# Moving the subtraction that makes the third bf16 part of the rotated q and k from VectorE to GpSimd

### What does this kernel compute?

```python
x = x + attn_a(layernorm(x), Wqkv, bqkv, Wo, bo)
x = x + ffn(layernorm(x), qweight, scale, zero, bias)
x = x + attn_b(layernorm(x), wq, wk, wv, wo)
x = x + ffn(layernorm(x), qweight, scale, zero, bias)

# in attn_b; H = 32, HD = 16
q = rotary((x @ wq).reshape(b, s, H, HD), cos, sin)   # o0 = x0*c - x1*s, o1 = x0*s + x1*c
k = rotary((x @ wk).reshape(b, s, H, HD), cos, sin)
v = (x @ wv).reshape(b, s, H, HD)
scores = einsum('bqhd,bkhd->bhqk', q, k) / sqrt(HD)   # then causal mask and softmax
out = einsum('bhqk,bkhd->bqhd', softmax(scores), v) @ wo
```

### What does the change do?

The step P3 is taken out of VectorE's branch of the program and put into GpSimd's. The operands, the buffers, the semaphore and its place in PLAN stay; so GpSimd issues it where the list has it between GpSimd's other steps, and waits there for P2.

```diff
@@ gpsimd, behind R1 @@
+                elif k == "P3":
+                    u = st[1]
+                    pool.wait_ge(done["P2"], upto("P2", u))
+                    nc.gpsimd.tensor_tensor(parts[:, u % 2, 2], SH[:, u % 2], parts[:, u % 2, 1], ALU.subtract
+                                            ).then_inc(done[k], 1)
@@ vector, behind RO @@
-                elif k == "P3":
-                    u = st[1]
-                    dve.wait_ge(done["P2"], upto("P2", u))
-                    nc.vector.tensor_tensor(parts[:, u % 2, 2], SH[:, u % 2], parts[:, u % 2, 1], ALU.subtract
-                                            ).then_inc(done[k], 1)
```

### Where does the old version spend its time?

How to read it: one execution, slowest core, us unless ns; L and a number is a source line. 1 busy time by engine, 2 the same in 40 slices (tenths; PEclk the granted TensorE clock), 3 DMA queues, 4 the chain that set the end, 5 groups by cost and what they waited for, 6 DMA issues and landing times.

```text
span 262.5 us, 6355 instructions
## 1 busy us (share of the span) xinstructions
PE 251.3 (96%) x2288; PEld 210.7 (80%) x2288; DVE 227.7 (87%) x416; ACT 142.3 (54%) x237; POOL 181.8 (69%) x226
## 2 busy tenths in 40 slices
PE   6989999999989999999999999999999999999993
PEld 3867888898979897887897899888788887777683
DVE  2879888777989999998799789989999899887896
ACT  4477798635274455457352658663437475266340
POOL 3185899999997929899759697466378554563371
PEclk9999999999999999999999999999999999999999
DMA  6999940502752846466048236563535525110204
GB/s 192 314 369 387 384 118 2 120 0 62 172 130 61 181 133 164 114 145 122 2 112 201 54 109 141 124 159 86 146 100 126 124 61 123 42 42 4 81 0 160
DMA packets 29110, 33.93 MB, mean 129 GB/s; under 512 B 4056, under 2 KB 20632, under 8 KB 29080
## 3 DMA queue, kind: packets, MB, share of 16 engines
q1 hardware_dynamic: 29080, 33.54, 47.3%
HBM read 25.00 MB, written 8.39 MB: 127 GB/s over the span
## 4 chain that ended last, share of the span: by engine, by line
PE 74%; DVE 8%; POOL 7%; issue 4%; ACT 3%; DMA 2%; SPq 1%; DVEq 0%; POOLq 0%; ACTq 0%
PE psum L964 12%; PE psum L966 11%; PE psum L965 11%; PE psum L1143 9%; PE psum L1128 6%; PE psum L1106 5%; PE psum L1058 4%; PE psum L1059 4%; PE psum L1130 3%; PE psum L1104 2%; PE psum L988 2%; ACT E L776 2%; PE psum L1048 2%; DMA X<-L_attn_a_x 2%; POOL X L606 2%
## 5 line engine op out<-in xcount | busy, mean ns | idle before, releaser
L633 POOL TENSOR_SCALAR_AFFINE_SELECT E<-E 128x512 f32<-128x512 f32 x64 | 40.4, 656 | 36.4 <-ACT E L776 36.2
L776 ACT ACTIVATE E<-psum 128x1536 f32<-128x1536 f32 x32 | 46.3, 1448 | 30.6 <-PE psum L1143 16.3
L913 DVE TENSOR_REDUCE nmax<-psum 128x4 f32<-128x512 f32 (+1 forms) x64 | 59.4, 944 | 1.9 <-PE psum L1106 1.8
L964 PE MATMUL psum<-XT_lo,wb_hi 128*128 128x256 f32 x128 | 37.5, 293 | 0.9 <-DVE XT_lo L839 0.9
L965 PE MATMUL psum<-XT_hi,wb_lo 128*128 128x256 f32 x128 | 36.2, 282 | 0.0
L966 PE MATMUL psum<-XT_hi,wb_hi 128*128 128x256 f32 x128 | 36.1, 282 | 0.0
L964 PE MATMUL psum<-wb_lo,XT_hi 128*128 128x256 f32 (+1 forms) x96 | 32.6, 340 | 0.1
L640 ACT ACTIVATE parts<-SH 128x512 bf16<-128x512 f32 x32 | 19.9, 626 | 21.8 <-POOL SH L626 12.6
L966 PE MATMUL psum<-wb_hi,XT_hi 128*128 128x256 f32 (+1 forms) x96 | 30.6, 319 | 0.0
L965 PE MATMUL psum<-wb_hi,XT_lo 128*128 128x256 f32 (+1 forms) x96 | 30.6, 319 | 0.0
L1106 PE MATMUL psum<-QK 128*128 128x128 bf16 x256 | 28.9, 220 | 0.2 <-DVE nmax L913 0.2
(11 more groups left out here) (119 smaller groups left out, 667.7 us busy)
## 6 DMA issues: line engine op xcount, KB each, us to landing
qk_parts<-parts SPq DMA_DIRECT2D x16, 384.0 KB, 2.8
QK<-qk_parts SPq DMA_DIRECT2D x32, 192.0 KB
QK<-qk_parts SPq DMA_DIRECT2D x32, 128.0 KB
X<-L_attn_a_x SPq DMA_DIRECT2D x8, 256.0 KB, 5.9
QK<-qk_parts SPq DMA_DIRECT2D x32, 64.0 KB
out<-X SPq DMA_DIRECT2D x6, 256.0 KB, 2.2
wb_raw<-L_attn_b_wk SPq DMA_DIRECT2D x1, 1024.0 KB, 10.1
wb_raw<-L_attn_b_wv SPq DMA_DIRECT2D x1, 1024.0 KB, 11.8
```

The lines of the kernel that those rows point to most:

```text
L633: last = nc.gpsimd.affine_select(out=e, in_=e, compare_op=ALU.is_ge, fill=0.0, base=0, pattern=[[0, GH], [1, P]], channel_multiplier=-1)
L776: nc.scalar.activation(E[:, n % 2], bank(3, 3), ACT.Exp, scale=float(HD) ** -0.5).then_inc(done[k], 1)
L913: nc.vector.tensor_reduce(nmax[:, u % 2, g::NG, t], (bank(1, 2) if t else bank(0)).rearrange("p (h k) -> p h k", h=GH), AX, ALU.max, negat ...
L964: nc.tensor.matmul(out_, stat[0], mov[1], start=first, stop=False)
```

### How long did it take before?

| what | value |
|---|---|
| median time | 264.28 us |
| the profiled execution's own time | 264.26 us |
| its span | 262.5 us |
| TensorE matmul busy | 251.3 us (96%) |
| VectorE busy | 227.7 us (87%), 416 instructions |
| ScalarE busy | 142.3 us (54%) |
| GpSimd busy | 181.8 us (69%), 226 instructions |
| GpSimd's idle time before the masks (MK), ended by the exponential | 36.2 us, 21 waits |
| DMA queue 1, share of 16 engines | 47.3% |
| the chain that ended last | PE 74%, DVE 8%, POOL 7% |
| granted TensorE clock | 0.998 |

### What was expected?

The prediction took TensorE to set the pace between 55 and 155 us. It summed 264.3 + 3 (first two units) + 2 (80 to 155 us) = 269.3 us and predicted 269.0 us, range 264.8 to 274.0 us.

### Faster or slower?

Change in run time: +2.8%.

The changed kernel takes 271.65 us (median of four runs, 271.49 to 272.37) against 264.33 us before (median of four). The recorded ratio of the runs is 1.0284, with a 95% interval of 1.0261 to 1.0307; the two medians alone give 1.0277. It is 7.3 us slower. One slow execution of the kernel before, of 490.66 us, is left out of the ratios of the two experiments beside which it ran, the small power and the missing third part.

What follows compares the result with a forecast made beforehand.

Steps and rivals of the forecast that it cites:

- TensorE leaves at most 1.6 us to win between 55 and 155 us: Between 55 and 155 us TensorE is busy 98.4 of 100 us, so relieving VectorE wins at most about 1.6 us.
- The change takes 10.9 us from VectorE: Sixteen subtractions of 0.68 us leave VectorE, 10.9 us in all.
- A subtraction on GpSimd takes 1.17 us: Each moved subtraction takes 1.17 us like R1, 18.7 us in all; about eleven, 12.9 us, fall between 55 and 155 us.
- The wait for ScalarE's rounding of the second part: In most units P3 directly follows R1 and P2, so GpSimd stands still about 0.75 us, up to 8 us more.
- About 3 us are lost at the first two units: From 53 to 73 us, P3 delays GpSimd's chain to the projection's matmuls: 1.2 us in unit 0, about 1.9 in unit 1.
- Between 80 and 155 us the masks wait behind the subtraction and cost 2 us: Between 80 and 155 us, masks wait behind P3 and hold up the products with V; 2 us allowed.
- after 155 us GpSimd's idle time takes up what comes: GpSimd's 36.2 us of waits for the exponential lie largely after 155 us and absorb the added work there.
- the strongest way to the other side: Bias adds and masks have slack, GpSimd's idle time hides P3, VectorE's relief wins: about 263.5 us; faster by over 0.5%: 0.07.

Runs made afterwards that it cites:

- the small power: Kernel before, VectorE still making the third part, plus a 128x4 power on GpSimd at P3's list place with its wait for P2: 268.91 us, ratio 1.0173.
- the missing third part: Kernel before with the third part left out on both engines, its buffer zeroed once, store and RO waiting for P2: 264.43 us, ratio 1.0009.

### Why the prediction had the direction right and the size too small

The main cause of the measured 7.3 us is that GpSimd's list, which runs in fixed order and had no gap ahead of several steps that others wait for, was lengthened by 16 subtractions of 1.16 us and their waits for ScalarE's rounding. The bias adds behind a subtraction came later, the third parts came out later because they now stand in that list themselves, and VectorE's two-operand instructions were stretched beside them. With VectorE making the third part and GpSimd doing a power of 1.02 us on hardly any data at the same places, the kernel already took 268.91 us, 4.3 us more than before. What lies between this and 7.3 us is not cut apart cleanly: the power is 0.14 us shorter than the subtraction, and about 0.8 of the 4.3 us come at a place where the change loses nothing. In the change's lag, by which each of TensorE's weight loads starts later than its twin in the kernel before, two waits for late loads make 1.4 and 1.8 us and two places with a stretched VectorE instruction 0.7 us each. No run put the subtraction at another place of GpSimd's list, or parted its 1.16 us from its waits.

- *TensorE leaves at most 1.6 us to win between 55 and 155 us.* This bound held, and the gain was less than the bound, none that can be measured: with the third part left out on both engines the kernel took 264.43 us, a ratio of 1.0009 (0.9983 to 1.0034).
- *The change takes 10.9 us from VectorE.* Its subtractions took 11.9 us in sum. With the third part left out its busy time fell by 8.1 us, with the change by only 4.6 us. VectorE's multiplications of the attention's output by the inverse sums rose from 7.8 to 12.2 us in sum; three of them, beside a moved subtraction, make 2.7 us of the rise, and the rest comes for the most part beside steps that GpSimd has in both kernels. The prediction had no term for this.
- *A subtraction on GpSimd takes 1.17 us, as the one of the same shape did.* It took a median of 1.164 us. Ten of the sixteen, not about eleven, started between 55 and 155 us. The Trainium skill, page "GPSIMD Engine Reference", section "Engine selection", calls two-input operations about twice as slow there as on VectorE; these rows show 1.164 against 0.680 us, a factor of 1.7.
- *The wait for ScalarE's rounding of the second part adds 0.75 us in most units, up to 8 us, as the moved subtraction follows GpSimd's own one directly.* The wait was 0.74 to 0.77 us where it occurred in full, but GpSimd's waits of this kind came to 3.8 us in six places. The list was misread: the one subtraction follows the other directly in 3 of the 16 units, and in the rest other steps of GpSimd lie between. Beyond the first two units the wait did not enter the sum.
- *About 3 us are lost at the first two units, where GpSimd stands in the chain.* By 78 us of the span the lag of TensorE's instructions had grown by 2.6 us in three jumps, from -0.3 to 2.3, so the size was nearly right, and the late bias add was the cause. What it held up first was another: not the projection's matmuls, but the first score matmul, whose PSUM bank was freed by a VectorE step behind a bias add. With units 0 to 3 alone on GpSimd the loss was 3.3 us; this includes 1.4 us for the parts of unit 2, which came late from the same list.
- *Between 80 and 155 us the masks wait behind the subtraction and cost 2 us; after 155 us GpSimd's idle time takes up what comes.* This is the step that failed. No jump of the lag is a product with V that waits for a mask, and from 80 to 150 us only a late load of the three parts added 1.4 us. From 155 us to the end the lag grew by another 3.2 us, and with units 4 to 15 alone on GpSimd the kernel lost 3.0 us. Of the 36.2 us that GpSimd idled before masks, 26.2 do lie after 155 us, as predicted, but 13.0 of these lie after 215 us, behind the last of the moved subtractions in the kernel before (211.3 us), and the rest did not lie where it was needed. The subtraction of unit 14 stood behind a mask, which itself waited 0.91 us for its exponential, and a norm; its store waited for it, and the loads of another unit's rows waited behind the store. With these loads put ahead of the store the kernel took 270.92 us, 6.4 us more than the kernel before instead of 7.3; the score matmuls then waited 1.1 us for the late parts themselves.

The sum came to 269.3 us, 5 us above the kernel before; the forecast put 269.0, without a reason for the difference. The measured loss is 7.3 us. By the lag, 2.3 us of it stand at 78 us where 3 were given, 1.8 us came from there to 155 us where 2 were given, and 3.2 us after 155 us, where nothing was given. So the two sizes that were given nearly hold, the second one by another way than the masks, and the missing stretch makes the difference. In the strongest way to the other side, GpSimd's idle time swallows the work and VectorE's relief wins. VectorE's relief won nothing that can be measured, and the idle time swallowed only a part: GpSimd's busy time rose by 16.0 us and the kernel lost 7.3.

### What carries over to other kernels?

In this kernel, the engine that works through a fixed list paid for an added step not by its share of busy time, but where the step stood ahead of something that another engine was waiting for: four units of sixteen cost 3.3 us, the other twelve 3.0. Idle time behind an added step does not bring it forward, and idle time ahead of it, as the 0.91 us before a mask in this list, makes it later. When a step is moved, look at its neighbours in the list one by one, and at the queue that has to wait for the moved step's result. Before relieving an engine, ask what the relief is worth: leave the step out altogether and measure, or read how often the pacing engine waits for it. Work moved from VectorE to GpSimd can also come back on VectorE, as it did here in instructions with two operands in SBUF: an update of x that took 0.74 us took 1.67 us beside a moved subtraction.

### What did the runs show of the hardware?

VectorE's multiplication of 128x256 numbers with both operands in SBUF took 0.43 us when it started 0.12 us behind a GpSimd power on 128x4 numbers, and 1.32 us when it started 0.12 us behind a GpSimd subtraction of 128x512: it then ended 0.28 us after the subtraction did. VectorE's own subtraction, started on the same signal as an idle one on GpSimd, had a median of 0.96 us and up to 1.65 us, against a median of 0.68 us and up to 1.11 us in the kernel before. The order of the starts mattered: when VectorE's subtraction began 0.04 to 0.05 us ahead of GpSimd's power, at 70.1 and 139.0 us of the kernel with the power, VectorE's took 0.69 us and the power 1.52 us. The power of 128x4 numbers held GpSimd for 1.02 us in the median, nearly as long as the subtraction of 128x512 (1.16 us).
